# A graph network on one core: the search for source rows moved from indirect DMAs to VectorE, and two output products of each edge slot moved into the edge layers

### Which function is being tuned?

```python
def _gin_conv(h, src, dst, eps, W1, b1, W2, b2):
    agg = jax.ops.segment_sum(h[src], dst, num_segments=N_NODES)
    z = (1.0 + eps) * h + agg
    return jax.nn.relu(z @ W1 + b1) @ W2 + b2
...
for l in range(3):
    h = _gin_conv(h, src, dst, eps[l], W1[l], b1[l], W2[l], b2[l]); xs.append(h)
gnn = concatenate(xs, -1) @ Wf + bf
...
x = layernorm(x + gnn)
x = layernorm(x + attention(x, edge_attr_64, src, dst, ...))   # softmax of the edges of each dst
```

### Which lines change?

- `row_of_node` goes, with the write that fills it with node numbers (50000 x 16 words) and its two passes (392 indirect DMAs). The ends of the runs are written once as a table of 196 rows of 128 (`run_ends`). For each tile of 128 slots VectorE counts how many tiles begin at or below the source, which names the tile that can hold it (`count_tiles`, `pick_tiles`). GpSimd gathers that tile's row of ends (196 indirect DMAs of 64 KB), and VectorE compares it with the source (`match`). Both searches stand between the two `add_constant` pieces of a step.
- In the node stage the edge slots' rows keep only the product that goes to `y1_table`. The other two (`re` with the output half of `MG1`, `xdT` with `W0f`) leave; `xdT` and `re` are stored instead, and the second and third layers load them and do one product each. The second layer no longer loads the partial sums or adds the constant in a separate pass.
- The preparation waits for a first part of the weights only, and has another order.
- The source rows of the second layer's first four units are gathered at the end of the node stage. Some instruction loops of the edge layers are unrolled (`straight` for `pipeline`).

```diff
@@ prepare @@
-            sp.wait_ge(owned, 1)
-            sp.dma_start(m.row_of_node.rearrange("(p n) c -> p (n c)", p=125),
-                         own.rearrange("p n c -> p (n c)")).then_inc(own_out, 16)
...
+            sp.wait_ge(ends_ready, 2)
+            sp.dma_start(m.run_ends[0:HI, :], ends[:, 0, :]).then_inc(ends_out, 16)
+            sp.dma_start(m.run_ends[HI:TILES, :], ends[0:LO, 1, :]).then_inc(ends_out, 16)
...
-            nc.gpsimd.iota(own[:, :, :], pattern=[[1, N // 125], [0, WORDS]], base=0, channel_multiplier=N // 125
-                           ).then_inc(owned, 1)
...
-            pe.wait_ge(w_in, 16 * W_DMAS)
+            pe.wait_ge(w_first, 16 * FIRST_DMAS)
...
@@ node stage, SyncE: store @@
-                    sp.dma_start(edge_rows(m.y1_table, edge + N), rows_s[h][:, :, 0:P]
+                    sp.dma_start(edge_rows(m.y1_table, edge + N), rows_s[h][:, :, :]
                                  ).then_inc(rows_stored[h], 16)
-                    sp.dma_start(edge_rows(m.skip_rows, edge), rows_s[h][:, :, P:2 * P]
-                                 ).then_inc(rows_stored[h], 16)
+                    sp.wait_ge(xdT_ready[h], i + 1)
+                    settle(sp, passed_sp)
+                    sp.dma_start(m.slot_x[:, bass.DynSlice(edge, ET)], xdT[h][:, :]).then_inc(xd_stored[h], 16)
+                    sp.wait_ge(re_ready[h], i + 1)
+                    settle(sp, passed_sp)
+                    sp.dma_start(m.slot_r1[:, bass.DynSlice(edge, ET)], re[h][:, :]).then_inc(re_stored[h], 16)
...
@@ node stage, TensorE: edge_rows_out @@
-                pe.wait_ge(xdT_ready[h], i + 1)
                 reuse(pe, rows_out[1 - h], i + h)
                 for j in range(ER):
                     cut = slice(j * P, (j + 1) * P)
-                    nc.tensor.matmul(e2[:, j, :], re[h][:, cut], m.MG1[:, :], start=True, stop=True,
-                                     skip_group_check=True)
-                    last = nc.tensor.matmul(e2[:, j, P:2 * P], xdT[h][:, cut], m.W0f[:, :], start=False,
-                                            stop=True, skip_group_check=True)
+                    last = nc.tensor.matmul(e2[:, cut], re[h][:, cut], m.MG1[:, 0:P], start=True, stop=True)
...
@@ node stage, VectorE @@
+            def count_tiles(i):
+                for k in range(CHUNK):
+                    col = bass.DynSlice(i * CHUNK + k, 1)
+                    nc.vector.tensor_scalar(below[:, k, :], m.tile_first[:, :], m.src_f[:, col], 0.0, ALU.is_le,
+                                            ALU.add, accum_out=count[:, col]).then_inc(counted, 1)
...
+            def match(i, h):
+                dve.wait_ge(ends_loaded[h], 32 * (i + 1))
+                reuse(dve, matched[h], i)
+                for j in range(ER):
+                    col = bass.DynSlice(i * CHUNK + h * ER + j, 1)
+                    last = nc.vector.scalar_tensor_tensor(out=hit[h][:, j, :], in0=ends_in[h][:, j, :],
+                                                          scalar=m.src_f[:, col], in1=m.slot_pos[:, :],
+                                                          op0=ALU.is_equal, op1=ALU.mult,
+                                                          accum_out=found[:, col])
+                last.then_inc(matched[h], 1)
...
                 add_constant(i, 0)
+                match(i, 0)
+                match(i, 1)
+                if ahead:
+                    count_tiles(i + 2)
+                    pick_tiles(i + 2)
+                if found_all:
+                    find_rows()
                 add_constant(i, 1)
...
@@ node stage, GpSimd @@
-            for i in range(half):
-                gather(i + 1)
-                put_slots(2 * i)
-                put_slots(2 * i + 1)
...
-            for i in range(half, STEPS - 1):
-                gather(i + 1)
-                find_rows(2 * (i - half))
-                find_rows(2 * (i - half) + 1)
...
+            for i in range(STEPS):
+                gather(i)
+                load_ends(i)
+            pool.wait_ge(rows_found, 4)
...
+            for col in range(EARLY * ER):
+                nc.gpsimd.indirect_dma_start(
+                    out=m.early[col // ER][:, col % ER, :], out_offset=None, in_=m.y1_table,
+                    in_offset=bass.IndirectOffsetOnAxis(ap=m.src_row[:, col:col + 1], axis=0),
+                ).then_inc(early_in, 16)
...
@@ edge layers, TensorE: products @@
                 if final:
                     for j in range(ER):
-                        last = nc.tensor.matmul(pr[q % 2][:, j, 0:P], re[q][:, j * P:(j + 1) * P], m.G3[:, :],
-                                                start=True, stop=True)
+                        cut = slice(j * P, (j + 1) * P)
+                        nc.tensor.matmul(pr[q % 2][:, j, 0:P], own_in[q][:, cut], m.W0f[:, :],
+                                         start=True, stop=False)
+                        last = nc.tensor.matmul(pr[q % 2][:, j, 0:P], re[q][:, cut], m.G3[:, :],
+                                                start=False, stop=True)
...
+                    last = nc.tensor.matmul(pr[q % 2][:, j, P:2 * P], own_in[q][:, cut], m.MG1[:, P:2 * P],
+                                            start=False, stop=True, skip_group_check=True)
...
@@ edge layers, VectorE @@
-            def add_constant(n, q):
-                dve.wait_ge(part_ready, n + 1)
-                nc.vector.tensor_tensor(s_out[q][:, :, :], s_out[q][:, :, :], m.cf[:, 0:ER, :], ALU.add
-                                        ).then_inc(sum_ready, 1)
```

More of the change, by code:

```diff
@@ L29 @@
 RING = 4
+EARLY = 4
 LAST_NODE = N - NT
@@ L98, in lay_out @@
     m.skip_rows = nc.dram_tensor("skip_rows", (EP, D), F32).ap()
-    m.row_of_node = nc.dram_tensor("row_of_node", (N * WORDS, 1), I32).ap()
+    m.slot_x = nc.dram_tensor("slot_x", (P, EP), F32).ap()
+    m.slot_r1 = nc.dram_tensor("slot_r1", (P, EP), F32).ap()
+    m.run_ends = nc.dram_tensor("run_ends", (TILES, P), F32).ap()
     m.dst_list = nc.dram_tensor("dst_list", (EP + 2, 1), I32).ap()
@@ L137, in lay_out @@
     m.slots = sb("slots", [P, EP])
+    m.early = [sb(f"early{n}", [P, ER, P]) for n in range(EARLY)]
     return m
@@ L181, in prepare @@
         cols = sb("cols", [P, 4, TILES])
-        eq = sb("eq", [P, 2, TILES])
+        eq = sb("eq", [P, TILES])
+        goes_on = sb("goes_on", [P, 2, P])
+        ends = sb("ends", [P, 2, P])
+        ones = sb("ones", [1, P])
+        pos_i = sb("pos_i", [P, P], I32)
         W1 = sb("W1", [P, 2, P])
@@ L207, in prepare @@
         eq_ready = sem("eq_ready")
+        ones_ready = sem("ones_ready")
+        goes_on_ready = sem("goes_on_ready")
+        ends_ready = sem("ends_ready")
+        ends_out = sem("ends_out")
         idx_done = sem("idx_done")
+        w_first = sem("w_first")
         w_in = sem("w_in")
@@ L277, in prepare @@
         ]
+        FIRST_DMAS = len(first_loads)
         W_DMAS = len(loads)
@@ L282, in _ @@
             with nc.allow_non_contiguous_dma(reason="a few hundred bias values, once"):
+                for dst, src in first_loads:
+                    act.dma_start(dst, src).then_inc(w_first, 16)
                 for dst, src in loads:
@@ L336, in _ @@
             last.then_inc(w2_turned, 1)
[L338 to L342, removed]
             pe.wait_ge(w2T_ready, 1)
@@ L350, in _ @@
             last.then_inc(products, 1)
[L352 to L355, removed]
             for l in range(LAYERS):
@@ L359, in _ @@
             last.then_inc(products, 1)
+            pe.wait_ge(floats, 4)
+            for q in (3, 0, 1):
+                nc.tensor.transpose(pT[q][:, 0:P], rows_f[:, q, 0, :], m.ident[:, :])
+                last = nc.tensor.transpose(pT[q][:, P:TILES], rows_f[0:LO, q, 1, :], m.ident[0:LO, 0:LO])
+                last.then_inc(turned, 1)
+            pe.wait_ge(cols_ready, 3)
+            pe.wait_ge(ones_ready, 1)
+            nc.tensor.matmul(pT[1][:, 0:TILES], ones[:, :], cols[0:1, 0, :], start=True, stop=True
+                             ).then_inc(turned, 1)
+            nc.tensor.matmul(pT[0][:, 0:P], W2T[:, 2, :], Wf[:, 3, :], start=True, stop=True)
+            nc.tensor.matmul(pT[2][:, 0:1], W1[:, 0, :], b2[:, 0:1], start=True, stop=True)
+            nc.tensor.matmul(pT[2][:, 1:2], W1[:, 1, :], b2[:, 1:2], start=True, stop=True
+                             ).then_inc(products, 1)
         @block.vector
@@ L403, in _ @@
-            nc.vector.scalar_tensor_tensor(out=m.slot_to[:, :], in0=eq[:, 1, :], scalar=float(SKIP),
-                                           in1=cols[:, 0, :], op0=ALU.mult, op1=ALU.add).then_inc(idx_done, 1)
+            dve.wait_ge(floats, 4)
+            nc.vector.tensor_tensor(goes_on[:, 0, :], rows_f[:, 0, 0, :], rows_f[:, 2, 0, :], ALU.is_equal
+                                    ).then_inc(goes_on_ready, 1)
+            nc.vector.tensor_tensor(goes_on[0:LO, 1, :], rows_f[0:LO, 0, 1, :], rows_f[0:LO, 2, 1, :], ALU.is_equal
```

(163 more changed lines are left out.)

80 lines of the change are left out of this document (28 added, 52 removed).

### What did one profiled run look like?

One profiled execution on the slowest core, in us unless ns is written; L12 is line 12 of the kernel. 1 busy time (PEld: TensorE's weight loads), 2 busy tenths in 40 slices (PEclk: granted clock), 3 DMA queues, 4 the chain that ended last, 5 costly groups with the idle time before them and its releaser, 6 DMA issues. The chain is left out here.

```text
span 2180.8 us, 45773 instructions
## 1 busy us (share of the span) xinstructions
PE 1838.9 (84%) x11647; PEld 1534.5 (70%) x11647; DVE 1504.1 (69%) x5481; ACT 1209.3 (55%) x2859; POOL 1585.8 (73%) x1586
## 2 busy tenths in 40 slices
PE   1999999999999999999756666577777988888884
PEld 1899999999998988989644444455555766666663
DVE  2477777777777777777757676799993666556663
ACT  0556556565565565555446665577773455555554
POOL 2777777777777777777577775777766677777766
PEclk9999999999999999999989999655558999999997
DMA  3556656656656556565457777455553222222210
GB/s 114 161 186 190 205 182 197 205 178 202 197 169 212 181 181 207 173 198 194 143 153 199 198 201 195 126 145 149 146 136 102 61 61 61 62 60 61 58 33 14
DMA packets 347747, 321.22 MB, mean 147 GB/s; under 512 B 79871, under 2 KB 259970, under 8 KB 347268
## 3 DMA queue, kind: packets, MB, share of 16 engines
q1 hardware_dynamic: 293684, 244.75, 34.6%
q0 software_dynamic: 50176, 74.55, 14.4%
q10 hardware_dynamic: 3808, 1.06, 0.2%
HBM read 138.65 MB, written 186.04 MB: 149 GB/s over the span
## 5 line engine op out<-in xcount | busy, mean ns | idle before, releaser
L1049 POOL DMA_INDIRECT gs_l<-y_table,src_row x392 | 397.3, 1013 | 154.9 <-issue 91.2
L1062 PE MATMUL pt_l<-ident,gs_l 128*128 128x128 f32 x392 | 107.1, 365 | 185.2 <-DMA gs_l<-y_table,src_row 184.9
L887 POOL DMA_INDIRECT gs<-in_x_dram,src_idx x196 | 190.1, 970 | 99.3 <-issue 58.8
L1384 POOL DMA_INDIRECT gs_at<-x_table,src_row x196 | 197.0, 1005 | 77.8 <-issue 56.5
L1394 POOL DMA_INDIRECT out_dram<-fin_at,final_to x196 | 199.0, 1016 | 72.4 <-issue 57.8
L907 POOL DMA_INDIRECT src_row<-row_of_node,src_word x196 | 204.1, 1042 | 59.8 <-issue 59.8
L898 POOL DMA_INDIRECT row_of_node<-slot_row,slot_to x196 | 196.2, 1001 | 59.8 <-issue 59.5
L891 POOL DMA_INDIRECT gd<-in_x_dram,dst_idx x196 | 188.0, 959 | 59.8 <-issue 59.8
L1062 PEld LDWEIGHTS pt_l<-ident,gs_l 128*128 128x128 f32 x392 | 48.2, 170 | 257.2 <-issue 131.5
L853 DVE TENSOR_TENSOR u<-ob,cf 128x512 f32<-128x512 f32 x98 | 67.5, 689 | 181.6 <-PE ob L637 177.9
L616 PE MATMUL yb<-MG,r 128*128 128x128 f32 x1568 | 191.0, 275 | 0.0
(11 more groups left out here) (210 smaller groups left out, 5385.3 us busy)
## 6 DMA issues: line engine op xcount, KB each, us to landing
x_in<-in_x_dram SPq DMA_DIRECT2D x98, 256.0 KB
y_table<-y1s SPq DMA_DIRECT2D x98, 256.0 KB
y_table<-y2s SPq DMA_DIRECT2D x98, 256.0 KB, 3.8
x_table<-x1s SPq DMA_DIRECT2D x98, 256.0 KB, 2.1
out_dram<-fins SPq DMA_DIRECT2D x98, 256.0 KB, 3.1
skip_in_l<-skip_rows SPq DMA_DIRECT2D x196, 128.0 KB
dst_wide<-dst_list SPq DMA_DIRECT2D x49, 256.5 KB
y_table<-rows_s SPq DMA_DIRECT2D x98, 128.0 KB
```

The source lines that it names most:

```text
L887: nc.gpsimd.indirect_dma_start(out=gs[h][:, j, :], out_offset=None, in_=a["x"], in_offset=bass.IndirectOffsetOnAxis(ap=m.src_idx[:, col:co ...
L1049: nc.gpsimd.indirect_dma_start(out=gs[q][:, j, :], out_offset=None, in_=src_table, in_offset=bass.IndirectOffsetOnAxis(ap=m.src_row[:, col ...
L1062: last = nc.tensor.transpose(pt[q % 2][:, j * P:(j + 1) * P], gs[q][:, j, :], m.ident[:, :])
L1384: nc.gpsimd.indirect_dma_start(out=gs[q][:, j, :], out_offset=None, in_=m.x1_table, in_offset=bass.IndirectOffsetOnAxis(ap=m.src_row[:, co ...
```

### How long did it take before?

| | before |
|---|---|
| median of 3 runs | 2168.79 us (2166.89 to 2169.53) |
| the profiled execution | 2182.53 us, its span 2180.8 us |
| granted TensorE clock, mean | 0.931 of full speed |
| busy PE / DVE / ACT / POOL | 1838.9 / 1504.1 / 1209.3 / 1585.8 us |
| prepare | about 0 to 50 us |
| node stage, with the first layer over the slots | about 50 to 1090 us |
| second and third layer | gathers from 1093.2 to 1623.6 us |
| attention | gathers from 1640.4 us |

### What happened to the run time?

The edit saved 3.6% of the run time.

The median went from 2169.16 us to 2092.78 us (2088.22 to 2096.07, 4 runs): a ratio of 0.9639, 95% interval 0.9605 to 0.9672, or 76.4 us less. The profiled execution took 2092.80 us, its span is 2091.1 us.

A forecast was written before the change was run, and what follows sets the result against it. The prediction took TensorE to bound the node stage and gathers to pace the edge layers; 50 us (node stage) + 14 (preparation) + 8 (edge layers) = 72 us off 2169 us gave 2097 us, range 2062 to 2145 us.

The forecast's parts named there:

- 14 in the preparation: Preparation: without the 3.2 MB write of row_of_node the stage was expected to end about 14 us earlier.
- 8 in the edge layers: Edge layers, paced by 392 gathers at 1.4 us each: eight gathers moved into the node stage's end save about 8 us.
- The step that failed: Node stage: TensorE binds it, and 1.2 us a step, 58 us over 49 steps, return if nothing else becomes the limit.
- the forecast of 50 us: Node stage: 50 us counted of the 58 us, since shorter edge work leaves less to hide the evictions behind.
- The cut of TensorE's work: Node stage, each step: four W0f products of 0.192 us removed, four others narrowed from 0.298 to 0.193 us; 1.2 us.
- The prediction's price of the search: VectorE in the node stage: eight added instructions at 0.36 us each, 2.9 us a step.
- a pause of 3.4 us: VectorE's pause before the output constant, about 3.4 us a node-stage step, in which the search should just fit.
- The strongest way to the other side: Node stage: search costs 5.8 us a step, VectorE sets 22 us steps, 45 us longer, about 2192 us; slower given 0.07.

### Why the time fell, and where the prediction was off

The predicted 2097 us, range 2062 to 2145, was near the measured 2092.8 us, but the terms were not: 50 us were expected in the node stage, 14 in the preparation and 8 in the edge layers, and 40.4, 29.9 and 6.5 us were measured (against a profile of the kernel before whose execution took 2170.2 us). That the sum came so near is in part luck, as misses offset each other.

**The main cause in the node stage is that two engines were full at once, and the change relieves both.** Before, a step took 20.60 us. TensorE had 20.6 us of work in it (1009.8 us busy in 49 steps), and GpSimd had 16 indirect DMAs, 1.285 us from one to the next, 20.6 us. The change takes 1.72 us a step from TensorE and four DMAs, 5.1 us, from GpSimd, and the step falls to 19.68 us. The runs show that neither is enough. With the products moved alone the step was 20.73 us, with TensorE standing 1.2 us a step for gathered rows, and the kernel took 2185.9 us, 0.7% more than before. With the search moved alone the step was 20.60 us, and the kernel took 2133.5 us, with the gain outside the node stage. With the whole change but four tiny indirect DMAs a step added, so that GpSimd again had 16, the step was back at 20.61 us, and the kernel took 2137.6 us.

**The step that failed** is the sentence that TensorE binds the node stage and that 1.2 us a step come back "if nothing else becomes the limit". Something else already was the limit. The prediction noted that GpSimd loses 196 of 784 DMAs, and gave it no part in the sum. The trace of the kernel before could have shown it: from 600 to 900 us GpSimd's three groups had 230.8 us of busy time and 70.5 us of idle time, all of it "issue", together the whole 300 us. Its busy share of 77% hid that, as it leaves out the 0.30 us between two DMAs. The Trainium skill, "Perfetto Trace Analysis", section "What 'DMA-bound' means", names an issuing engine whose track is solid DMA slices as a limit of its own; these traces agree, with the 0.30 us gaps counted in. For the product part alone the forecast of 50 us would have been wrong outright.

**The cut of TensorE's work was mis-sized too: 1.2 us a step counted, 1.72 us measured.** The prediction took four W0f products of 0.192 us and four narrowed ones. But each product is two matmul records, so a step has eight of each (116 in some 14.5 steps). And the busy time of a group divided by its records is not what a record costs, as matmuls overlap. From the first moved product to the next work it was 1.31 us in each half of a step and became 0.45 us. The step was 20.6 us and not 21.1, which came from too low a count of steps.

**Why 40 us came back, and not 84 (1.72 us in 49 steps).** Of the 1.72 us a step 0.92 us came back, 44 us over the 48 steps between the first and the last transpose of x, because VectorE, with the search added, now sets the step. The prediction's price of the search was about right: 2.9 us a step forecast, 2.76 us measured. The comparison with a pause of 3.4 us was not. That pause was VectorE's wait for TensorE, and it shrinks when TensorE has less to do: less 1.72 us it would be 1.7 us. VectorE's old step without its pause and with the search gives an estimate of 20.60 - 3.44 + 2.76 = 19.9 us, near the 19.68 us measured. TensorE gave the other 0.8 us back standing: 0.50 us of it passes in each step before the output products of the second tile, which wait for VectorE's addition. The run with every compare done twice shows the limit: the search took 1.10 us a step more, the step 1.07 us, and the kernel 49.4 us. The rest of the node stage grew by 3 us; the eight early gathers of the second layer now stand at its end, and whether they are the whole reason was not tried.

**The preparation was mis-sized by half: 14 us forecast, 29.9 us measured.** The mechanism was right, and its price was not. With the 3.2 MB write put back alone the node stage began 23.1 us later and the kernel took 20.0 us more. Loads that SyncE issued behind the write then took up to 7.67 us to issue instead of 0.30 to 0.39 us. In the kernel before a weight load that ScalarE issued at 14.9 us was also still awaited at 35.5 us, so not only the write's own queue was late. The remaining 6.8 us belong to the rest of the new preparation (the first part of the weights, the order, one list fewer to turn), for which the prediction had no term; they were not taken apart.

**The edge layers were sized about right.** The second layer, from its first gather to its last sum, became 9.2 us shorter (263.0 to 253.8 us). With the search moved and the products kept in the node stage it was just as short (253.3 us), so the early gathers and the unrolled loops together made the gain, and the products did not. The third, from there to attention's first gather, became 2.7 us longer (279.1 to 281.8 us). Without its added product, but with the new loops, it took 280.9 us; with the product and the old loops 284.0 us. So the product costs 0.9 us there by one comparison and 4.9 us by the other.

**The strongest way to the other side came in a milder form.** It was a VectorE that outgrows the pause, at twice the compare's price, and sets the step at 22 us. VectorE did outgrow the pause, but because the pause shrank, and it set the step at 19.68 us, below the old one.

What stays open: with the products moved alone the kernel was not the same but 0.7% slower. The node stage was 9.9 us longer than in the kernel before, about 6 us of it in the steps, with GpSimd at 1.297 us a DMA instead of 1.285, and the edge layers were 4.3 us longer. Why the DMAs stood further apart was not tried.

### What carries over to other kernels?

Before counting a cut on the engine that shows no idle time, add up busy and "issue" time for each of the others over the same stretch: an engine that waits for nobody is full whatever its busy share, and a cut pays only down to the next full engine. A pause that is a wait for the engine you relieve shrinks with it, so work put into the pause has to fit into what will be left of it. When a change has two parts on two engines, run each part alone; here neither alone shortened the node stage, where both took 40 us from it. A large write that nobody needs at once should not stand ahead of small loads.

### What did the runs show of the hardware that was not expected?

- An indirect DMA of 128 rows from GpSimd took about the same whether a row has 4 bytes (1.01 to 1.05 us) or 512 (0.95 to 1.08 us), with 0.30 us to the next. Between these sizes the count sets the cost, not the bytes.
- In the third layer TensorE's granted clock changed and the time hardly did. One 50 us window each of the kernel before (in the profile of 2170.2 us) and of the changed one (PE, PEld, DVE, ACT, POOL busy and instructions; then the clock, the DMA share and GB/s):

```profile
1450.00:1500.00 50.00, 38.75 (x149) 28.83 (x150) 46.96 (x189) 36.12 (x94) 38.47 (x38) 0.50 0.57 146
```

```profile
1370.00:1420.00 50.00, 33.81 (x224) 25.92 (x224) 46.79 (x186) 35.91 (x95) 38.12 (x40) 1.00 0.69 198
```

  Before, the clock stood at 0.50, the lower of its two levels (1.2 GHz), and in the changed kernel at 1.00 (2.4 GHz). VectorE was busy for 47 of the 50 us in both. With the search moved and the products kept in the node stage the layer's mean clock was 0.51 and it took 280.9 us; in the changed kernel the mean was 0.95 and it took 281.8 us. So the full clock gave no time back here. With it TensorE was busy for less time with the added products (33.81 us) than without them at half (38.75 us).
